# Gates before small loads, and stages with one barrier, in a two-layer mixture-of-experts kernel

**Profile.** How to read it: one execution, slowest core, us unless ns; L and a number is a source line. 1 busy time by engine, 2 the same in 40 slices (tenths; PEclk the granted TensorE clock), 3 DMA queues, 4 the chain that set the end, 5 groups by cost and what they waited for, 6 DMA issues and landing times. The chain is left out here.

```text
span 686.9 us, 10095 instructions; the slowest of 8 cores (682.1 to 686.9 us)
## 1 busy us (share of the span) xinstructions
PE 552.7 (80%) x3504; PEld 457.0 (67%) x3504; DVE 492.5 (72%) x1144; ACT 375.0 (55%) x562; POOL 145.0 (21%) x133
## 2 busy tenths in 40 slices
PE   0219988899963299795699997799997669999996
PEld 0218976677732299674578885688885557778885
DVE  5684877667735848671899996767672977798885
ACT  2334742667641167462678773466664225777774
POOL 4465547010002035310720002300000521000000
PEclk9999997999985589889699999999999788999999
DMA  6521000111000000043232200010100000211001
GB/s 148 155 77 43 1 1 5 27 32 32 17 1 0 1 1 1 1 112 103 77 93 92 78 14 1 15 33 24 25 16 1 0 1 0 83 43 62 31 31 31
DMA packets 25480, 25.99 MB, mean 38 GB/s; under 512 B 3807, under 2 KB 20723, under 8 KB 25430
## 3 DMA queue, kind: packets, MB, share of 16 engines
q1 hardware_dynamic: 25430, 25.34, 12.7%
HBM read 21.08 MB, written 0.59 MB: 32 GB/s over the span
## 5 line engine op out<-in xcount | busy, mean ns | idle before, releaser
L805 DVE CUSTOM_DVE_ANT_0 ec_sums<-ec_ps_s,k_within 128x256 f32<-128x256 f32 x128 | 48.2, 420 | 21.9 <-PE ec_ps_s L935 21.8
L799 DVE TENSOR_REDUCE b_mx<-b_ps_s 128x2 f32<-128x512 f32 x64 | 43.1, 687 | 18.4 <-PE b_ps_s L935 18.3
L1096 ACT ACTIVATE ec_pT<-ec_ps_t 128x512 f32<-128x512 f32 x64 | 38.1, 598 | 29.1 <-PE ec_ps_t L957 28.0
L1096 ACT ACTIVATE b_pT<-b_ps_t 128x512 f32<-128x512 f32 x64 | 37.9, 597 | 21.2 <-PE b_ps_t L948 20.5
L600 ACT ACTIVATE d_hh<-d_h 128x1024 fp32r<-128x1024 f32 x36 | 37.2, 1056 | 18.4 <-DVE d_h L645 18.3
L590 ACT ACTIVATE f_h<-f_ps_h 128x1024 f32<-128x1024 f32 x36 | 36.6, 1027 | 16.4 <-PE f_ps_h L422 16.3
L590 ACT ACTIVATE d_h<-d_ps_h 128x1024 f32<-128x1024 f32 x36 | 36.5, 1026 | 15.1 <-PE d_ps_h L422 15.1
L600 ACT ACTIVATE f_hh<-f_h 128x1024 fp32r<-128x1024 f32 x36 | 38.0, 1061 | 7.0 <-DVE f_h L645 6.8
L420 PE MATMUL d_ps_y<-d_hh,k_stack_hi 128*128 128x512 f32 x72 | 29.7, 412 | 13.2 <-DVE d_hl L654 13.2
L654 DVE TENSOR_TENSOR d_hl<-d_h,d_hh 128x1024 fp32r<-128x1024 f32 x32 | 38.9, 1248 | 0.3
L654 DVE TENSOR_TENSOR f_hl<-f_h,f_hh 128x1024 fp32r<-128x1024 f32 x32 | 38.8, 1221 | 0.1
(11 more groups left out here) (510 smaller groups left out, 1760.2 us busy)
## 6 DMA issues: line engine op xcount, KB each, us to landing
k_rawstack<-in_L_ffn_w SPq DMA_DIRECT2D x12, 256.0 KB, 4.0
k_rawstack<-in_L_ffn_routed_up SPq DMA_DIRECT2D x8, 256.0 KB, 3.4
k_rawstack<-in_L_ffn_routed_down SPq DMA_DIRECT2D x8, 256.0 KB, 3.9
d_gates_wide<-gate_rows SPq DMA_DIRECT2D x4, 512.0 KB, 3.7
d_xT<-gate_rows SPq DMA_DIRECT2D x4, 512.0 KB, 3.8
f_gates_wide<-gate_rows SPq DMA_DIRECT2D x4, 512.0 KB, 3.5
f_xT<-gate_rows SPq DMA_DIRECT2D x4, 512.0 KB, 3.7
b_kz<-b_ks SPq DMA_DIRECT2D x28, 64.0 KB, 2.0
```

What stands on the lines that cost most here:

```text
L799: ins = dve.tensor_reduce(mx[:, u, :], ps_s[:, head % 2, :, :], AX.X, ALU.max)
L805: ins = dve.tensor_tensor_reduce(sums[:, head % 2, c, :], ps_s[:, head % 2, c, :], dist["within"][:, c, :], 1.0, LOWEST, ALU.add, ALU.max, ...
L1096: act.activation(pT[:, head % (QUADS * HG), :, :], ps_t[:, head % 2, :, :], ACT.Exp, scale=SM_SCALE).then_inc(sem["probs"], 1)
```

**Old kernel.**

| | before |
|---|---|
| time, median of 3 runs | 689.36 us (687.42 to 690.48) |
| the profiled execution: time | 688.64 us |
| its span, slowest core (all cores) | 686.9 us (682.1 to 686.9) |
| TensorE matmul busy | 552.7 us, 80% |
| VectorE busy | 492.5 us, 72% |
| ScalarE busy | 375.0 us, 55% |
| GpSimd busy | 145.0 us, 21% |
| granted TensorE clock, cores' means | 0.917 to 0.929 |

**Task.**

```python
x = x + 0.5 * L0_ffn(layernorm(x), ...)      # expert choice: each of 8 experts takes 65 of 256 tokens
x = x + L0_attn(layernorm(x), ...)           # 16 heads of 8
x = x + 0.5 * L0_ffn(layernorm(x), ...)
x = x + 0.5 * L1_ffn(layernorm(x), ...)      # token choice
x = x + L1_attn(layernorm(x), ...)           # attention, layernorm, MLP, layernorm
x = x + 0.5 * L1_ffn(layernorm(x), ...)

def L1_ffn(x, ...):                          # H, F, E_ROUTED, K = 128, 512, 8, 2
    shared = expert(x, shared_up, shared_down)
    probs = softmax(x @ router_w)
    top_p, top_i = top_k(probs, K)
    gates = einsum('bsk,bske->bse', top_p, one_hot(top_i, E_ROUTED))
    routed = sum(gates[..., e:e+1] * expert(x, routed_up[e], routed_down[e]) for e in range(E_ROUTED))
    return shared + routed + x
# expert(x, up, down) = gelu(x @ up) @ down
```

**Patch.** Three parts. In the token-choice stage the gates' write and the reads for the first two experts are issued ahead of the second routed stack and of the small loads, and each read is issued in two halves with a semaphore each. A stage's semaphores are cleared by GpSimd with no barrier after it, and become free for reuse one stage later. The block that loaded the inputs ahead of the first stage is gone: its loads are issued inside the first stage, x in two halves with a semaphore each, and the first stage's normalisation goes by units.

```diff
 class Names:
     def close(self):
         if self.sems:
-            self.nc.clear_and_free_semaphores(self.sems)
-            self.nc.all_engine_barrier(sem_only=True)
+            if self.has_block:
+                for sem in RETIRED:
+                    self.nc.release_semaphore(sem)
+                RETIRED[:] = []
+            RETIRED.extend(self.sems)
+            nums = sorted(sem.num for sem in self.sems)
+            first = nums[0]
+            for a, b in zip(nums, nums[1:] + [None]):
+                if b != a + 1:
+                    self.nc.gpsimd.sem_clear(range(first, a + 1))
+                    first = b
...
 # normalise_and_route
         def _(sp):
+            if start:
+                for dst, src, done in start["loads"]:
+                    sp.dma_start(dst, src).then_inc(done, 16)
             for e in ahead["routing"]:
                 load_expert(sp, ahead["buffers"], ahead["weights"], e)
...
         def _(dve):
-            layernorm_stats(dve, T, st, tmp, s_stats, s_var)
+            if start:
+                dve.memset(T["neg_half"][:, :], -0.5).then_inc(start["neg_half"], 1)
+            for u in range(UNITS):
+                if start:
+                    dve.wait_ge(start["x"][u], 16)
+                layernorm_stats(dve, T, st, tmp, s_stats, s_var, slice(u * UT, (u + 1) * UT), u)
...
 # token_choice
         def _(sp):
             def widen_gates(r):
...
-                sp.dma_start(wide[r % 2][:, :, :].rearrange("p u w -> p (u w)"), gate_rows[r:r + 1, :].to_broadcast([P, UNITS * UW])).then_inc(s_wide[r % 2], 16)
+                for i in range(UNITS):
+                    sp.dma_start(wide[r % 2][:, i, :], gate_rows[r:r + 1, i * UW:(i + 1) * UW].to_broadcast([P, UW])).then_inc(s_wide[r % 2][i], 16)
             if first_time:
                 load_stack(sp, S, 2)
-                for dst, src, done in loads:
-                    sp.dma_start(dst, src).then_inc(done, 16)
-                load_stack(sp, S, 3)
             sp.wait_ge(s_gT, UNITS)
             sp.dma_start(gate_rows[:, :], gT[:, :, :].rearrange("e u w -> e (u w)")).then_inc(s_rows, 16)
             sp.wait_ge(s_rows, 16)
             for r in range(E):
                 if first_time and 2 <= r and r + 2 < NE:
                     load_stack(sp, S, r + 2)
                 widen_gates(r)
+                if first_time and r == 1:
+
+                    load_stack(sp, S, 3)
+                    for dst, src, done in loads:
+                        sp.dma_start(dst, src).then_inc(done, 16)
...
             def apply_gate(m):
                 r, i = divmod(m - SHARED, UNITS)
-                dve.wait_ge(s_wide[r % 2], 16 * (r // 2 + 1))
+                dve.wait_ge(s_wide[r % 2][i], 16 * (r // 2 + 1))
...
 # program
-            with nc.Block() as block:
-                @block.sync
-                def _(sp):
-                    for dst, src in start_loads:
-                        sp.dma_start(dst, src).then_inc(s_start, 16)
-                    sp.wait_ge(s_start, 16 * len(start_loads))
-
-                @block.vector
-                def _(dve):
-                    dve.memset(T["neg_half"][:, :], -0.5)
-
```

More of the change, by code:

```diff
@@ L115, in bcast, with __init__ @@
     return ap.unsqueeze(2).to_broadcast([ap.shape[0], ap.shape[1], n])
+RETIRED = []
 class Names:
-    def __init__(self, nc, ctx, tag):
-        self.nc, self.ctx, self.tag, self.sems = nc, ctx, tag, []
+    def __init__(self, nc, ctx, tag, has_block=True):
+        self.nc, self.ctx, self.tag, self.sems, self.has_block = nc, ctx, tag, [], has_block
         ctx.callback(self.close)
@@ L163, in layernorm_rstd, with normalise_and_route @@
     pool.tensor_tensor(T["rstd"][:, ts], tmp[:, 1, ts], T["neg_half"][:, ts], ALU.pow).then_inc(s_rstd, 1)
-def normalise_and_route(nc, tag, T, router_w, ahead=None, loads=()):
+def normalise_and_route(nc, tag, T, router_w, ahead=None, loads=(), start=None):
     x, mean, rstd, ident, xn = T["x"], T["mean"], T["rstd"], T["ident"], T["xn"]
@@ L192, in _, with constants_loaded @@
                 sp.dma_start(dst, src).then_inc(done, 16)
+        def constants_loaded(eng):
+            if start:
+                eng.wait_ge(start["constants"], 32)
         @block.vector
         def _(dve):
-            layernorm_stats(dve, T, st, tmp, s_stats, s_var)
+            if start:
+                dve.memset(T["neg_half"][:, :], -0.5).then_inc(start["neg_half"], 1)
+            for u in range(UNITS):
+                if start:
+                    dve.wait_ge(start["x"][u], 16)
+                layernorm_stats(dve, T, st, tmp, s_stats, s_var, slice(u * UT, (u + 1) * UT), u)
             for u in range(UNITS):
@@ L205, in _ @@
         def _(pool):
-            for ts in (slice(0, UT), slice(UT, TILES)):
-                layernorm_rstd(pool, T, tmp, s_var, s_rstd, ts)
+            if start:
+                pool.wait_ge(start["neg_half"], 1)
+            for u in range(UNITS):
+                layernorm_rstd(pool, T, tmp, s_var, s_rstd, slice(u * UT, (u + 1) * UT), u)
             for e in ahead["routing"]:
@@ L212, in _ @@
         def _(pe):
+            constants_loaded(pe)
             for u in range(UNITS):
@@ L226, in _ @@
         def _(act):
+            constants_loaded(act)
             act.activation(warm[:, :], ident[:, 0:1], ACT.Exp)
@@ L462, in token_choice @@
         s_c, s_in, s_out, s_gates = (n.sem(k) for k in ("chain", "shifted", "exp_done", "gates_ready"))
-        s_turn, s_gT, s_wide = n.sem("gates_turned"), n.sem("gates_stored"), [n.sem(f"gates_wide{b}") for b in range(2)]
+        s_turn, s_gT, s_wide = n.sem("gates_turned"), n.sem("gates_stored"), [[n.sem(f"gates_wide{b}{i}") for i in range(UNITS)] for b in range(2)]
         s_rows = n.sem("gates_in_memory")
@@ L1631, in _, with expert_choice_ffn @@
                 act.activation(oT[:, k * 512:(k + 1) * 512], ps_o[:, k, :], ACT.Copy).then_inc(s_oT, 1)
-def expert_choice_ffn(nc, tag, T, W, ahead, pool_experts=None, loads=(), late_loads=()):
+def expert_choice_ffn(nc, tag, T, W, ahead, pool_experts=None, loads=(), late_loads=(), start=None):
     with ExitStack() as ctx:
@@ L1639, in expert_choice_ffn @@
                  xn=n.sb("xn", [P, TILES, D]), xn_hi=n.sb("xn_hi", [P, TILES, D], F32R), xn_lo=n.sb("xn_lo", [P, TILES, D], F32R))
-        normalise_and_route(nc, tag + "r", T, W["router"], ahead=ahead, loads=loads)
+        normalise_and_route(nc, tag + "r", T, W["router"], ahead=ahead, loads=loads, start=start)
         gates_expert_choice(nc, tag + "g", T, ahead)
@@ L1647, in program @@
     with ExitStack() as ctx:
-        n = Names(nc, ctx, "k")
+        RETIRED[:] = []
+        n = Names(nc, ctx, "k", False)
         T = {"x": n.sb("x", [P, TILES, D]), "mean": n.sb("mean", [P, TILES]), "rstd": n.sb("rstd", [P, TILES]),
@@ L1673, in program @@
              "s_raw": [n.sem(f"stack_in{b}") for b in range(2)], "s_wh": n.sem("stack_hi"), "s_wl": n.sem("stack_lo")}
-        start_loads = [(T["x"][:, :, :], A["L0_attn_x"].rearrange("b (c p) d -> p (b c) d", p=P)), (T["ident"][:, :], A["c_ident"]),
-                       (router0[:, :], A["L0_router_T"])]
+        x_in = A["L0_attn_x"].rearrange("b (c p) d -> p (b c) d", p=P)
+        start = {"x": [n.sem(f"x_loaded{u}") for u in range(UNITS)], "constants": s_start, "neg_half": n.sem("neg_half_set")}
+        start["loads"] = [(T["x"][:, u * UT:(u + 1) * UT, :], x_in[:, u * UT:(u + 1) * UT, :], start["x"][u]) for u in range(UNITS)]
+        start["loads"] += [(T["ident"][:, :], A["c_ident"], s_start), (router0[:, :], A["L0_router_T"], s_start)]
         sel_loads = [(T["va"][k][:, :, :, :].rearrange("p c h w -> p (c h w)"), A["c_sel"][:, k * 2 * HEADS * HW:(k + 1) * 2 * HEADS * HW]) for k in range(2)]
@@ L1708, in program @@
         with ExitStack() as c:
-            m = Names(nc, c, "w0")
+            m = Names(nc, c, "w0", False)
             W0 = {"b1": m.sb("b1", [P, E, FC]), "b2": m.sb("b2", [P, E]), "router": router0, "buffers": weight_buffers(m, 3, E, E, S["raw"])}
@@ L1731, in program @@
                             for r, g, c in ((2, E - 2, E), (0, 0, 0)))
-            expert_choice_ffn(nc, "a", T, W0, first, prepare_layer0, [(*pair, s_l0) for pair in layer0_loads], first_stacks)
+            expert_choice_ffn(nc, "a", T, W0, first, prepare_layer0, [(*pair, s_l0) for pair in layer0_loads], first_stacks, start)
             attention(nc, "b", T, attn0, None, T["x"], True, split_shared)
@@ L1763, in program @@
         with ExitStack() as c:
-            m = Names(nc, c, "e")
+            m = Names(nc, c, "e", False)
             a_all = m.sb("a_all", [P, TILES, D])
```

**Outcome.** The edit saved 1.0% of the run time.

| | before | after |
|---|---|---|
| time, median of 4 runs each | 689.92 us (687.42 to 690.63) | 682.43 us (681.67 to 683.79) |
| ratio of the times, 95% interval | | 0.990 (0.9868 to 0.9932) |
| the profiled execution: time | 688.64 us | 683.79 us |
| its span, slowest core (all cores) | 686.9 us (682.1 to 686.9) | 682.0 us (669.5 to 682.0) |
| VectorE's wait before the first gated unit, mean of 8 cores | 14.4 us | 2.8 us |

A forecast was written before the change was run, and what follows sets the result against it. The prediction held the kernel bound by waits, not TensorE, where the change acts. It summed 12.4 - 4 + 1 + 3 + 3.5 = 16 us, taking 689.4 to 673.5 us, range 667 to 681.

The forecast's parts named there:

- the earlier gates: First token-choice stage: with the gates' write issued first, VectorE's wait before the first gated unit shrinks, gaining about 12.4 us.
- the start: Kernel start: first normalisation and weights no longer wait for all inputs, GpSimd's two splits move earlier; about 3 us gained.
- the boundaries between stages: Between stages: about half of the some 0.66 us engines stand at two barriers goes, at ten boundaries; 3.5 us gained.
- The other token-choice stage: Token-choice stage whose queue is empty, with a wait of 2.7 us: half-size reads take off about 1 us.
- The wait given back: First token-choice stage: third expert's gates, behind the small loads, land near 343.5, wanted near 338 to 340; 4 us charged.
- The forecast's way to a slower kernel: Small loads hold up third expert's gates and weight stacks by 20 us or more, TensorE's clock falls; 693 us; slower 0.015.
- What the hold was: SyncE's queue, first token-choice stage: one of twenty small loads held it for 13.53 us, delaying the gates' write.
- What the new order alone is worth: First token-choice stage: gates' write ahead of the small loads gains 12.4 us, less 4 us for the third expert's wait.

**Why the prediction was wrong.**

Main cause: a small load of 83 rows of 4 KB, which kept the queue from issuing for more than 10 us, and not the order of the queue by itself, delayed the gates, and the change moved it from ahead of the first expert's gates to ahead of the third's. The wait before the first gated unit fell from 14.4 to 2.8 us (means of eight cores), and a new wait of 10.4 us appeared at the third expert. Where this load and a smaller one of 83 rows were cut into 80 and 3 rows and nothing else was touched, the new wait was gone on every core and the changed kernel took 671.6 us instead of 682.4. So the earlier gates gave little, and most of the 7.5 us that the change did gain came from its other parts, the start and the boundaries between stages above all: with the queue's old order put back and all else as changed the kernel took 684.3 us, some 5 us below the kernel before.

- **The earlier gates: right.** The forecast took 12.4 us off the first wait; 11.6 us came off. The other token-choice stage was to gain 1 us from reads of half the size; its wait fell from 2.6 to 1.8 us.
- **The wait given back: mis-sized, and this is the step that failed.** The forecast charged 4 us for the gates of the third expert, held up by the small loads. It was 10.4. The mechanism was seen, and each of its three times was off in the same direction, counted from the first gated unit. The charge of 4 us takes the gates to be wanted after some 25 us, and VectorE wanted them after 21.9. Some 2 us of this miss are a slip in the sum: the forecast gave four units 23 us from a start at 314.5, which is 337.5, and wrote 338 to 340; the units then started 5.7 us apart, just as it had estimated. The gates were to be asked for after 24.5 us and were after 25.6; and they were to land in 4.5 us and took 6.7, while the stacks issued just ahead of them and just behind were under way too, at 311 GB/s with all DMA engines busy. The three misses, 3.1, 1.1 and 2.2 us, make up the 6.4 us. A small difference of two large times had no business being a single number of 4 us in a sum. The forecast's way to a slower kernel named this very wait, at 20 us or more; half of that came.
- **What the hold was: not asked.** The forecast took the 13.53 us for which one load's row held the queue as they stood. That row was the query bias, of 512 bytes; the cause stood two rows ahead of it, the load of 332 KB in 83 rows. During the hold the DMA engines were busy to 0.06, as much as one of sixteen, at 26 to 27 GB/s. In the trace's records of single packets the load's 83 packets ran one behind another, never more than two at once, in 12.9 to 14.3 us on the eight cores, and the row of the bias is merely where the issue stood while they did. The Trainium skill, page DMA: Bandwidth & Descriptors, section Why a DMA increments its semaphore by 16 and not by 1, says that a transfer runs on the largest number of engines up to 16 that divides the slowest dimension of both sides; 83 is prime, so by it one engine carries all. The trace agrees, with the share of 0.06, and so does the cut to 80 and 3 rows, with 10.8 us.
- **What the new order alone is worth: overrated.** The forecast's net was 12.4 less 4, so 8.4 us. With the queue's old order put back and all else as changed the kernel took 684.3 us, about 2 us more than the changed one, with runs that overlap (681.7 to 683.8 us and 681.8 to 686.7); the stage went from 128.7 to 131.2 us.
- **The start: right in size, by another road.** 3 us were forecast and 3.4 us were there when the second stage began, 0.4 of them from the boundary between. The forecast let GpSimd's two weight splits end earlier and release the second half of the normalisation with them. In fact the normalisation ended before they began on seven of the eight cores: its eight instructions took 2.3 us in a row, where before they were spread over 4.2 to 4.3 us on five cores and 6.4 us on three. On the eighth core it still ran beside the splits, took 6.4 us and ended with them, and the second stage began at 19.3 us instead of 16.3 to 17.2. So the size was met in part by luck.
- **The boundaries: right where they show, lost in part.** 0.35 us for each of ten were forecast. The gap itself went from 0.66 to 0.27 us, and the second expert-choice layer, with three boundaries, became 0.9 us shorter. But from the choosing stage's start to that of the token-choice stage, over six boundaries, only 0.8 us came out: the first attention, from its statistics to the next stage, took 99.9 us instead of 98.8, with its code unchanged and the cores spread from 98.2 to 101.6. Why it did, and whether it is more than scatter, stays open. If the 7.3 us between the mean spans are taken less 3.0 for the start, 1.2 for the two waits and 0.8 for the other token-choice stage, 2.3 us are left for all ten boundaries (an estimate), where 3.5 were forecast.

TensorE's clock moved with the wait. On the slowest core of the kernel before, TensorE did nothing from 320 to 330 us, behind the first wait, and its granted clock was 0.62 of 2.4 GHz from 330 to 340. With the new wait it was busy for 1.05 us between 340 and 350, and its clock was 0.68 there and 0.81 from 350 to 360, so each time a mixture of its two levels of 1.2 and 2.4 GHz. With the two loads cut it was 0.83 from 310 to 320, behind the short first wait, and 1.00 from 320 to 350.

**What to carry to other kernels.**

A queue's long row names where the issue stopped, not what stopped it: look at the DMA share in that stretch, and if it is one sixteenth, look at the row counts of the transfers just ahead: 83 rows were slow here, 80 and 128 were not. Mend that transfer before reordering anything, since work moved behind a hold waits there as well; here cutting 83 rows into 80 and 3 was worth 10.8 us, and the new order at most some 2 us. When a forecast contains a wait that moves, work out both of its ends in time from rows, and give their difference a range, because each end's small error counts in full.

**What the runs showed of the hardware.**

A DMA of 128 rows or of 80 and one of 83 rows are not alike: in the hold that the 83 rows caused the core's DMA moved 26 to 27 GB/s at a share of 0.06, and just behind it 311 GB/s at a share of 1.02. Such a load stops the issuing of others on its queue: one load further on, the query bias, 512 bytes, took 10.6 to 12.0 us to issue, over the cores of the changed kernel, and 0.4 to 1.3 us with the rows cut and the order the same. Its issue ended 2.1 us before the load's last packet on every core. The load's 83 packets of 4 KB ran at most two at once, and with the rows cut 8 to 20 at once, in 2.0 to 4.9 us instead of 12.9 to 14.3. Which engine carried them the records do not name. That the cut removes the hold is shown; other ways to cut the 83 rows were not run.
